# The state-space stage of a fused six-layer kernel, rebuilt: rows of B and C spread by DMA instead of by selection matmuls

## The chip, the cores and the metric

The kernel runs on one NeuronCore of a Trainium2 chip. The metric is the device time of one execution in microseconds. Before the change, three runs gave a median of 3223.78 us, from 3211.68 to 3230.22.

## The reference

A "macaron" stack of two blocks on x of (4, 512, 256), float32, each sublayer added to x after a layer norm: a routed feed-forward layer (8 experts, top 2), attention with 16 heads, the same feed-forward layer, a routed feed-forward layer with 64 experts, a state-space layer, and the 64-expert layer again. Only the state-space layer matters here. Its inner width is 512 channels (32 heads of 16), with 16 states for each channel:

```
zxbc = h @ in_proj_w.T            # z 512, x 128, B 128, C 512
dt = softplus(h @ dt_in_proj_w.T @ dt_proj_w.T + dt_proj_b)
x = silu(conv(repeat(x to 512 channels), 4 taps) + conv_b)
for each step in time:            # per channel p and state n
    h[p, n] = h[p, n] * exp(dt[p] * A[p, n]) + (dt[p] * x[p]) * B[group of p, n]
    y[p] = sum over n of h[p, n] * C[head of p, n]
out = ((y + D * x) * silu(z)) @ out_proj_w.T
```

## The kernel before

All activations lie with channels on the 128 partitions and time (512) on the free axis; xT holds x for 4 batches and 2 channel tiles. Six layers follow one another, F0A, attention, F0B, F1A, SSM, F1B. The five engine programs (SP, POOL, PE, ACT, DVE, each one function) are written out by hand and meet at semaphores. The feed-forward layers (unchanged) multiply in fp32r, with high and low parts split by ScalarE and VectorE; SP loads a weight record (line 344) and broadcasts a routing row from the DRAM tensor route_t to the partitions of each expert (line 354).

The state-space stage first normalises all four batches (`normalise_all`, lines 559 and 1029), projects B and the input of dt for all, splits B into high and low fp32r parts, and lets VectorE build the diagonal matrices of the convolution (line 1216). Then a loop over 4 batches with 4 jobs each. A **job** is a tile of 128 of the 512 channels; it has 16 **steps**, one for each state n, and each step is a whole scan over the 512 time positions:

- PE spreads row n of B to the 128 channels by a selection matrix (`sel_b`, two fp32r matmuls into PSUM), and row n of C by `sel_c` (two more), all through line 545.
- ACT computes the decay exp(A\*dt) (line 973) into one of four SBUF buffers.
- DVE multiplies dt\*x by the spread B (line 1268), scans over time (line 1274), and multiplies the state by the spread C (line 1261, one step late).
- POOL adds that product to y (line 509); it also makes dt\*x (497) and applies the gate (514).

Between the steps of one job stand the pieces of the next job: projections (line 749, banks 4 and 5, in the order dt, x, convolution, C, z), softplus in parts on ACT and DVE (lines 951 to 957, 1225 to 1237), and the output product of the job before (759, added to xT at 1245). The tables PE_AT, ACT_AT, POOL_AT and DVE_AT say at which step each piece stands. Loop counters are registers here, so projections of this stage may show without a shape. SP only moves the split rows of B to the partitions where the selection matmul wants them, eight copies for a batch (lines 385, 386).

Of the kernel before, what the change touches and what calls it, by code (L numbers as in the profile page):

```python
# [20 lines left out]
DECAYS = 4  # L21
# [9 lines left out]
def macaron_kernel(nc, a, out):  # L31
# [24 lines left out]
    OZ, OX, OB, OC = 0, DI, 2 * DI, 2 * DI + DXB  # L56
    WIN = OC + DI
    REC = 2 * KT * P + C
# [3 lines left out]
    with ExitStack() as ctx:  # L62
# [19 lines left out]
        bqh = sb("bqh", [2 * NST, JT, SEQ], F32R)  # L82
        bql = sb("bql", [2 * NST, JT, SEQ], F32R)
        sel_b = sb("sel_b", [2 * NST, NST, P], F32R)
        sel_c = sb("sel_c", [P, NST, P], F32R)
# [15 lines left out]
        NPAR = JT * (TAPS + 3 + NST) + E0  # L101
        params = sb("params", [P, NPAR])
        conv_w = params[:, 0:JT * TAPS].rearrange("p (j k) -> p j k", j=JT)
        conv_b, dt_b, d_skip = (params[:, JT * (TAPS + i):JT * (TAPS + i + 1)] for i in range(3))
        a_neg = params[:, JT * (TAPS + 3):JT * (TAPS + 3 + NST)].rearrange("p (j n) -> p j n", j=JT)
        bias0 = params[:, JT * (TAPS + 3 + NST):NPAR]
        iota0 = sb("iota0", [P, E0])
        epsc = sb("epsc", [P, 1])
        lg = sb("lg", [P, NT, R1])
# [15 lines left out]
        XPAD = SEQ + TAPS - 1  # L125
        ARENA = RING * XPAD + (NBATCH * KT + 6 * RING + DECAYS + 3) * SEQ
        arena = sb("arena", [P, ARENA])


        wts = [sq[:, c, 1, :] for c in range(RING)]  # L130
# [23 lines left out]

        zg, o = region(0, RING, SEQ)
        xpad, o = region(o, RING, XPAD)
# [5 lines left out]
        da, o = region(o, DECAYS, SEQ)  # L162
        bx, o = region(o, RING, SEQ)
        hst, o = region(o, RING, SEQ)
        hc, o = region(o, RING, SEQ)
        assert att_end <= o
        xns, o = region(o, NBATCH, KT, SEQ)
        assert o == ARENA

        convd = sq[:, :, :, :].rearrange("p r k s -> p (r k s)").rearrange("p (g n) -> p g n", n=P)  # L170
        dtx = xpad[:, :, TAPS - 1:XPAD]


        bh_all = xnh[:, :, :, :].rearrange("p r k s -> p (r k) s")
        bl_all = xnl[:, :, :, :].rearrange("p r k s -> p (r k) s")
        dt_in = xn[:, :, :, :].rearrange("p r k s -> p (r k) s")
# [58 lines left out]
        b_ready = sem("b_ready")  # L235
        b_hi = sem("b_hi")
        b_lo = sem("b_lo")
        dt_in_ready = sem("dt_in_ready")
        dt_in_kept = sem("dt_in_kept")
        bq_in = [sem(f"bq_in{j}") for j in range(JT)]  # L240
        proj_ready = sem("proj_ready")
        proj_taken = sem("proj_taken")
        diagonals = sem("diagonals")
        dt_abs = sem("dt_abs")
        dt_exp = sem("dt_exp")
        dt_one = sem("dt_one")
        dt_lost = sem("dt_lost")
        dt_log = sem("dt_log")
# [4 lines left out]
        c_lo = sem("c_lo")  # L253
        b_spread = sem("b_spread")
        c_spread = sem("c_spread")
# [4 lines left out]
        y_added = sem("y_added")  # L260
# [14 lines left out]
        NEARLY = 5 + 8  # L275
        NCONST = 24
# [27 lines left out]
        def x_before(layer):  # L304

            return KT * NBATCH * layer + (KT * (NBATCH * (JT - 1) + 1) if layer > SSM else 0)

        JOBS = 5
        PROJ_BANK = (4, 5, 4, 5, 4)
        PARTS = (1, KT, TAPS, KT, KT)  # L310
        JOB_NAMES = ("dt", "x", "conv", "C", "z")


        PE_AT = {"dt": 0, "x": 1, "put": 3, "conv": 5, "C": 10, "z": 13}
        ACT_AT = {"skip": 2, "dt": 3, "x": 5, "log": 7, "conv": 12, "C": 12, "z": 15}
        POOL_AT = {"dtx": 13}
        DVE_AT = {"add": 5, "one": 6, "sum": 8, "done": 9, "C": 12}
        STEPS = JT * NST
# [3 lines left out]
        def _(sp):  # L322
# [58 lines left out]
            def ssm():  # L381

                def move_b(b, j):
                    rows = slice(2 * NST * j, 2 * NST * (j + 1))
                    sp.dma_start(bqh[:, j, :].bitcast(F32), bh_all[rows, b, :].bitcast(F32)).then_inc(bq_in[j], 16)
                    sp.dma_start(bql[:, j, :].bitcast(F32), bl_all[rows, b, :].bitcast(F32)).then_inc(bq_in[j], 16)

                sp.wait_ge(b_lo, 1)
                for j in range(JT):
                    move_b(0, j)  # L390
                sp.wait_ge(b_lo, NBATCH)
                with sp.Fori(0, NBATCH - 1) as b:
                    for j in range(JT):

                        sp.wait_ge(bx_done, STEPS * b + NST * (j + 1) + RING)
                        sp.sem_inc(past_sp, 1)
                        move_b(b + 1, j)
# [29 lines left out]
        def _(pool):  # L427
# [8 lines left out]
            selt = arena[:, 8192:8192 + NST * P]  # L436
            selt_b = arena[:, 8192 + NST * P:8192 + 2 * NST * P]
            link(pool.memset(ones[:], 1.0 / C))
            link(pool.memset(epsc[:], EPS))
            link(pool.memset(ident[:], 0.0))  # L440
# [16 lines left out]
            link(pool.memset(selt, 0.0))  # L457
            link(pool.affine_select(out=selt.rearrange("p (n h m) -> p n h m", n=NST, h=HPT),
                                    in_=selt.rearrange("p (n h m) -> p n h m", n=NST, h=HPT),
                                    compare_op=ALU.not_equal, fill=1.0, base=0,  # L460
                                    pattern=[[1, NST], [NST, HPT], [0, NST]], channel_multiplier=-1))
            link(pool.tensor_copy(sel_c[:, :, :].rearrange("p n m -> p (n m)"), selt))
            link(pool.memset(selt_b, 0.0))
            link(pool.affine_select(out=selt_b.rearrange("p (n h m) -> p n h m", n=NST, h=2),
                                    in_=selt_b.rearrange("p (n h m) -> p n h m", n=NST, h=2),
                                    compare_op=ALU.not_equal, fill=1.0, base=0,
                                    pattern=[[1, NST], [NST, 2], [0, 64]], channel_multiplier=-1))
            link(pool.tensor_copy(sel_b[:, :, :].rearrange("p n m -> p (n m)"), selt_b[0:2 * NST, :]))
# [3 lines left out]
            pool.sem_inc(y_added, RING)  # L472
            pool.sem_inc(y_gated, 1)
# [17 lines left out]
            def ssm():  # L491

                def times_x(N, r):

                    pool.wait_ge(proj_taken, JOBS * N + 3 + RING)
                    pool.wait_ge(dt_done, N + 1)
                    pool.tensor_tensor(dtx[:, r, :], dt[:, r, :], xact[:, r, :], ALU.mult).then_inc(dtx_done, 1)

                times_x(0, 0)
                with pool.Fori(0, NBATCH) as b:  # L500
                    for j in range(JT):
                        J, r = JT * b + j, j % RING

                        pool.wait_ge(skip_set, J + 1)
                        for n in range(NST):
                            s = STEPS * b + NST * j + n
# [3 lines left out]
                            if n == POOL_AT["dtx"]:  # L510
                                times_x(J + 1, (j + 1) % RING)

# [22 lines left out]
        def _(pe):  # L535
# [184 lines left out]
            def ssm():  # L720
# [10 lines left out]
                def project(N, m, b, j, part):  # L731

                    if part == 0:
                        pe.wait_ge(proj_taken, JOBS * N + max(m, 1) + 1)
                        if m == 0:
                            pe.wait_ge(dt_in_kept, NBATCH)
# [632 lines left out]
```

## Time and profile before

| | |
|---|---|
| median of three runs | 3223.78 us (3211.68 to 3230.22) |
| the profiled execution | 3216.41 us |
| its span, first to last instruction | 3214.7 us |
| busy share of PE, DVE, ACT, POOL | 92, 58, 39, 34% |
| mean granted TensorE clock | 0.891 |
| DMA | 184.52 MB, mean 57 GB/s |

The page gives busy time by engine, the span in 40 slices of 80.4 us each, and groups of instructions by line. A busy PE is not PE at its peak. A group's idle time is what its engine stood before it, with what ended it.

### The profile page before, as it was taken

What the parts mean: (1) busy time and instruction counts of PE and PEld (TensorE: products, weight loads), DVE (VectorE), ACT (ScalarE), POOL (GpSimd) and SP (SyncE); (2) the same over time, 40 slices, a digit from 0 to 9 for tenths busy, and PEclk for the clock granted to TensorE, in tenths of its full rate; (3) what the DMA queues carried; (4) which work ended last, traced back from release to release, by engine and by line L of the source; (5) the groups of instructions that cost most, each with busy time, mean ns of one, the idle gap of its engine ahead of it and who ended that gap; (6) DMA issues with size and microseconds to landing.
All of it is one profiled execution on the core that took longest, in us unless ns stands there. A gap on an engine that the chain in (4) does not pass through costs nothing. (4 is left out here: it accounts for less than half of the span.)

```text
span 3214.7 us, 36967 instructions
## 1 busy us (share of the span) xinstructions
PE 2949.0 (92%) x11642; PEld 2041.8 (64%) x11642; DVE 1858.9 (58%) x2950; ACT 1248.9 (39%) x2160; POOL 1081.9 (34%) x697
## 2 busy tenths in 40 slices
PE   7989899999899899989998798989898879998998
PEld 5867578777677678868884333333333348886887
DVE  3444556555444534444443999888989954444444
ACT  3333433333343333333334544444445433333333
POOL 3312000000122123313330676666777723331332
PEclk8989999999899999989998867676877779998999
DMA  4322000000323144423330000000000013332333
GB/s 142 98 81 80 1 1 0 0 0 0 87 75 104 59 116 114 114 69 110 111 114 18 2 4 2 3 2 4 2 4 0 0 46 110 111 114 72 113 110 103
DMA packets 62776, 184.52 MB, mean 57 GB/s; under 512 B 10368, under 2 KB 10752, under 8 KB 62544
## 3 DMA queue, kind: packets, MB, share of 16 engines
q1 hardware_dynamic: 62672, 183.45, 19.7%
q14 instruction: 78, 0.64, 0.1%
q8 instruction: 26, 0.43, 0.1%
HBM read 178.01 MB, written 3.31 MB: 56 GB/s over the span
## 5 line engine op out<-in xcount | busy, mean ns | idle before, releaser
L545 PE MATMUL ps<-xnh,wslot 128*128 128x512 f32 x3008 | 1022.5, 402 | 47.6 <-ACT arena L838 47.6
L479 POOL TENSOR_TENSOR arena<-arena 128x512 f32<-128x512 f32 x376 | 484.1, 1288 | 1540.5 <-issue 565.6
L1127 DVE TENSOR_TENSOR iwl<-arena,iwh 128x512 fp32r<-128x512 f32 x376 | 260.4, 693 | 822.3 <-ACT iwh L843 822.3
L545 PEld LDWEIGHTS ps<-xnh,wslot 128*128 128x128 f32 x3008 | 584.7, 194 | 178.1 <-ACT arena L838 29.1
L843 ACT ACTIVATE iwh<-arena 128x512 fp32r<-128x512 f32 x376 | 237.8, 632 | 1014.4 <-POOL arena L479 1005.0
L509 POOL TENSOR_TENSOR arena<-arena 128x512 f32<-128x512 f32 x256 | 530.3, 2071 | 244.0 <-DVE arena L1261 241.7
L545 PE MATMUL ps<-xnl,wslot 128*128 128x512 f32 x1504 | 601.3, 400 | 0.0
L606 PE MATMUL ps<-iwh,wslot 128*128 128x512 f32 x1504 | 533.4, 397 | 13.8 <-DVE iwl L1127 13.6
L606 PEld LDWEIGHTS ps<-iwh,wslot 128*128 128x128 f32 x1504 | 283.0, 188 | 100.9 <-DVE iwl L1127 36.2
L545 PEld LDWEIGHTS ps<-xnl,wslot 128*128 128x128 f32 x1504 | 293.1, 195 | 61.2
L1274 DVE TENSOR_TENSOR_SCAN arena<-arena 128x512 f32<-128x512 f32 x256 | 330.4, 1291 | 0.6
L1122 DVE TENSOR_TENSOR arena<-arena,ps 128x512 f32<-128x512 f32 x376 | 257.0, 684 | 102.2 <-PE ps L545 65.3
L606 PE MATMUL ps<-iwl,wslot 128*128 128x512 f32 x752 | 294.5, 392 | 0.0
L545 PE MATMUL ps<-iwh,sel_c 128*128 128x512 f32 x256 | 162.4, 635 | 94.3 <-DVE arena L1261 92.3
L545 PEld LDWEIGHTS ps<-bqh,sel_b 32*128 32x128 f32 x256 | 59.1, 231 | 265.3 <-issue 206.7
L1268 DVE TENSOR_TENSOR arena<-arena,ps 128x512 f32<-128x512 f32 x256 | 172.3, 673 | 83.2 <-PE ps L545 73.7
L838 ACT ACTIVATE arena<-ps 128x512 f32<-128x512 f32 x376 | 218.3, 581 | 1.4 <-PE ps L545 1.3
L901 ACT ACTIVATE arena<-ps,nb 128x128 f32<-128x128 f32 (+3 forms) x256 | 133.3, 524 | 218.6 <-DVE nb L1180 218.6
L973 ACT ACTIVATE arena<-arena,params 128x512 f32<-128x512 f32 x256 | 172.3, 715 | 82.5 <-DVE arena L1274 81.8
L545 PEld LDWEIGHTS ps<-iwh,sel_c 128*128 128x128 f32 x256 | 59.4, 232 | 226.3 <-DVE arena L1261 154.1
L680 PE MATMUL ps<-arena 128*128 128x384 f32 (+3 forms) x512 | 187.6, 469 | 4.8 <-ACT arena L901 2.8
L1115 DVE TENSOR_TENSOR wslot<-wraw,wslot 128x768 fp32r<-128x768 f32 x188 | 181.3, 965 | 18.5 <-ACT wslot L850 10.4
(159 smaller groups left out, 3547.4 us busy)
## 6 DMA issues: line engine op xcount, KB each, us to landing
arena<-route_t SPq DMA_DIRECT2D x328, 256.0 KB, 3.9
wraw<-in_rec SPq DMA_DIRECT2D x188, 384.0 KB, 3.5
arena<-route_t SPq DMA_DIRECT2D x8, 448.0 KB, 3.6
arena<-route_t SPq DMA_DIRECT2D x8, 384.0 KB, 3.3
arena<-route_t SPq DMA_DIRECT2D x8, 320.0 KB, 4.9
xT<-in_x SPq DMA_DIRECT2D x2, 1024.0 KB, 7.8
out<-xT SPq DMA_DIRECT2D x4, 512.0 KB, 3.9
w_in<-in_w_in SPq DMA_DIRECT2D x1, 1664.0 KB, 9.9
```

The costliest lines, as they stand in the source:

```text
L479: pool.tensor_tensor(iw[:, c, :], prod[:, c, :], wbc[:, r, c, :], ALU.mult).then_inc(weighted, 1)
L509: pool.tensor_tensor(xact[:, r, :], xact[:, r, :], hc[:, n % RING, :], ALU.add).then_inc(y_added, 1)
L545: last = pe.matmul(bank, w, v, start=start and n == 0, stop=stop and n == len(pairs) - 1)
L606: last = pe.matmul(ps[:, 2 * c + k, :], w, v, start=start and n == 0, stop=stop and n == 2, skip_group_check=True)
L680: pe.matmul(ps[:, 4 + u % RING, at * P:(at + n) * P], qT[:, h // HPT, i * P:i * P + P], kpad[:, h % HPT, 0:n * P], start=True, stop=False)
L838: act.activation(gact[:, c, :], ps[:, 4 + c, :], ACT.Silu).then_inc(silu_done, 1)
L843: act.activation(iwh[:, c, :], iw[:, c, :], ACT.Copy).then_inc(hid_hi, 1)
L973: act.activation(da[:, n % DECAYS, :], dt[:, r, :], ACT.Exp, scale=a_neg[:, j, n:n + 1]).then_inc(decay_ready, 1)
L1115: dve.tensor_tensor(wslot[:, g % WSLOTS, 1, :], wraw[:, g % RAWS, :], wslot[:, g % WSLOTS, 0, :], ALU.subtract).then_inc(w_lo, 1)
L1122: dve.tensor_tensor(prod[:, c, :], gact[:, c, :], ps[:, 6 + c, :], ALU.mult).then_inc(prod_done, 1)
L1127: dve.tensor_tensor(iwl[:, c, :], iw[:, c, :], iwh[:, c, :], ALU.subtract).then_inc(hid_lo, 1)
L1274: dve.tensor_tensor_scan(hst[:, q, :], da[:, n % DECAYS, :], bx[:, q, :], 0.0, ALU.mult, ALU.add).then_inc(scanned, 1)
```

## The change

Only the state-space stage and its constants change.

- B and C are plain fp32. ACT copies the projected 128 rows to SBUF, SP stores them to DRAM (`b_rows`, `c_rows`), and loads them back with a step of 0 over partitions: for a pair of states 2 loads to 64 partitions each (`bb`) and 8 loads to 16 partitions each (`cb`), each partition getting 4 KB. Three slots of each (BSLOTS).
- Steps go in pairs: one product (VectorE, both operands in SBUF, dt\*x broadcast over the two), one scan over 1024 elements, whose first column of decays is 0 to part the two states, one product with C on POOL.
- ACT writes the decays to PSUM banks 0 to 3.
- PE sums over the states by an fp32 matmul with the identity into bank 4, after a first one with diag(D) (`skipd`) on the activated x. The gate is one product of VectorE from PSUM.
- The convolution is one matmul: SP copies the projected x four times, shifted, to four groups of 32 partitions (`turn_taps`), against a host-made matrix (`convd`).
- Batches are normalised one at a time, batch b+1 during batch b: centring on VectorE, scaling on POOL. Parts of softplus move from VectorE to ACT and POOL. dt\*x is a product of VectorE into SBUF.
- The output product is taken once for each batch, 4 channel tiles summed in PSUM.
- The selection matrices and their making on POOL go. All loops of the stage are written out in place of register loops.

```diff
-DECAYS = 4
+BSLOTS = 3
...
@@ sync
-                def move_b(b, j):
...
+                def turn_taps(N):
+                    b, j = divmod(N, JT)
+                    sp.wait_ge(proj_taken, NTH["x", b])
+                    if N >= RING:
+                        sp.wait_ge(proj_ready, NTH["conv", N - RING])
+                    sp.sem_inc(past_sp, 1)
+                    for k in range(TAPS):
+                        late = TAPS - 1 - k
+                        sp.dma_start(xtap[GROUP * k:GROUP * (k + 1), N % RING, late:SEQ],
+                                     xrow[GROUP * j:GROUP * (j + 1), b % RING, 0:SEQ - late]).then_inc(xtap_in[N % RING], 16)
...
+                def load_pair(J, p):
+                    b, j = divmod(J, JT)
+                    q, r = PAIRED * J + p, (PAIRED * J + p) % BSLOTS
+                    if p == 0:
+                        sp.wait_ge(c_stored, 16 * (J + 1))
+                        if j == 0:
+                            sp.wait_ge(b_stored, 16 * (b + 1))
+                    if q >= BSLOTS:
+                        sp.wait_ge(bx_done, q - BSLOTS + 1)
+                    sp.sem_inc(past_sp, 1)
+                    for h in range(2):
+                        row = (2 * j + h) * NST + 2 * p
+                        src = b_rows[b, row:row + 2, :].rearrange("n s -> (n s)").unsqueeze(0)
+                        sp.dma_start(bb[64 * h:64 * h + 64, r, :, :].rearrange("p n s -> p (n s)"),
+                                     src.broadcast_to([64, 2 * SEQ])).then_inc(bb_in[r], 16)
+                    if q >= BSLOTS:
+                        sp.wait_ge(hc_done, q - BSLOTS + 1)
+                    sp.sem_inc(past_sp, 1)
+                    for h in range(HPT):
+                        row = h * NST + 2 * p
+                        src = c_rows[J, row:row + 2, :].rearrange("n s -> (n s)").unsqueeze(0)
+                        sp.dma_start(cb[HD * h:HD * (h + 1), r, :, :].rearrange("p n s -> p (n s)"),
+                                     src.broadcast_to([HD, 2 * SEQ])).then_inc(cb_in[r], 16)
+
+                store_b(0)
+                turn_taps(0)
+                store_c(0)
+                for J in range(JB):
+                    if J + 1 < JB:
+                        turn_taps(J + 1)
+                    for p in range(PAIRED):
+                        load_pair(J, p)
...
@@ gpsimd
-            link(pool.memset(selt, 0.0))
...
+                        pool.wait_ge(scanned, q + 1)
+                        pool.wait_ge(cb_in[q % BSLOTS], 16 * HPT * (q // BSLOTS + 1))
+                        if q >= RING:
+                            pool.wait_ge(summed, q - RING + 1)
+                        pool.tensor_tensor(hc[:, q % RING, :, :], hst[:, q % RING, :, :], cb[:, q % BSLOTS, :, :],
+                                           ALU.mult).then_inc(hc_done, 1)
...
@@ tensor
+                def total(q):
+                    J, p = divmod(q, PAIRED)
+                    if p == 0:
+                        skip(J)
+                    pe.wait_ge(hc_done, q + 1)
+                    for i in range(2):
+                        last = pe.matmul(ps[:, Y_BANK, :], ident[:], hc[:, q % RING, i, :], start=False,
+                                         stop=p == PAIRED - 1 and i == 1, skip_group_check=True)
+                    last.then_inc(summed, 1)
...
+                for J in range(JB):
+                    at = job_slots(J)
+                    for p in range(PAIRED):
+                        if p in at:
+                            project(*at[p])
+                        if PAIRED * J + p >= 2:
+                            total(PAIRED * J + p - 2)
...
@@ scalar
+                square(0)
+                rstd(0)
+                for kind in ("B", "x", "dt_in"):
+                    keep(kind, 0)
+                exp_abs(0)
                 log_one(0)
+                keep("C", 0)
+                conv(0)
+                gate(0)
...
+                        if q >= RING:
+                            act.wait_ge(scanned, q - RING + 1)
+                        for i in range(2):
+                            n = 2 * p + i
+                            last = act.activation(ps[:, 2 * (q % RING) + i, 1:SEQ], dt[:, J % RING, 1:SEQ], ACT.Exp,
+                                                  scale=a_neg[:, j, n:n + 1])
+                        last.then_inc(decay_ready, 1)
...
@@ vector
+                def times_b(q):
+                    r = q % BSLOTS
+                    if q % PAIRED == 0:
+                        dve.wait_ge(dtx_done, q // PAIRED + 1)
+                    dve.wait_ge(bb_in[r], 32 * (q // BSLOTS + 1))
+                    if q >= BSLOTS:
+                        dve.wait_ge(scanned, q - BSLOTS + 1)
+                    dve.tensor_tensor(bx[:, r, :, :], dtx.unsqueeze(1).broadcast_to([P, 2, SEQ]), bb[:, r, :, :],
+                                      ALU.mult).then_inc(bx_done, 1)
...
+                        if q + 1 < PAIRED * JB:
+                            times_b(q + 1)
+                        if p == 1 and J:
+                            gate_y(J - 1)
+                        if j == 0 and b and p in (3, 4):
+                            add_out(b - 1, p - 3)
+                        if p == 3 and j == 1 and b + 1 < NBATCH:
+                            centre_one(b + 1)
+                        scan(q)
```

## Rows read from the trace of the kernel before

**Rows 1.** Slices of the page; windows view of the loop (busy times, clock, DMA)

```profile
PEld 5867578777677678868884333333333348886887
DVE  3444556555444534444443999888989954444444
...
1771.00:2594.00 823.00, 720.35 (x1428) 303.67 (x1428) 735.91 (x881) 383.55 (x497) 577.49 (x289) 0.72 0.01 2
```

**Rows 2.** The timeline at the stage's end (start, duration, instruction, idle before)

```profile
2598.56 0.69 DVE L1245 TENSOR_TENSOR xT<-ps,xT 128x512 f32<-128x512 f32 x1 [1.02 <-PE ps L759]
```

**Rows 3.** The timeline at the start of the stage

```profile
1709.10 2.48 DVE L1154 SCALAR_TENSOR_TENSOR xT<-ps,xT 128x512 f32<-128x512 f32 x4 [1.28 <-PE ps L606]
...
1720.54 1.45 ACT L822 ACTIVATE sq<-ps,epsc 128x512 f32<-128x512 f32 x2
1721.11 3.60 PE L545 MATMUL ps<-xT,ones 128*128 128x512 f32 x8
...
1771.23 1.26 POOL L497 TENSOR_TENSOR arena<-arena 128x512 f32<-128x512 f32 x1 [65.80 <-DVE arena L1237]
```

**Rows 4.** Groups by line within the loop (xcount, busy us, mean ns, idle before)

```profile
L509 POOL TENSOR_TENSOR arena<-arena 128x512 f32<-128x512 f32 x256 | 530.3, 2071 | 244.0 <-DVE arena L1261 241.7
L1274 DVE TENSOR_TENSOR_SCAN arena<-arena 128x512 f32<-128x512 f32 x256 | 330.4, 1291 | 0.6
L1261 DVE TENSOR_TENSOR arena<-arena,ps 128x512 f32<-128x512 f32 x256 | 173.7, 678 | 0.5
L973 ACT ACTIVATE arena<-arena,params 128x512 f32<-128x512 f32 x256 | 172.3, 715 | 82.5 <-DVE arena L1274 81.8
L1268 DVE TENSOR_TENSOR arena<-arena,ps 128x512 f32<-128x512 f32 x256 | 172.3, 673 | 83.2 <-PE ps L545 73.7 <-issue 7.7 <-POOL arena L497 1.6
L973 ACT ACT_TABLE_LOAD x48 | 61.6, 1283 | 0.9
```

**Rows 5.** Windows view of two jobs; timeline of a projection at the low clock

```profile
2185.40:2241.40 56.00, 53.02 (x93) 22.24 (x92) 45.21 (x56) 23.95 (x32) 35.35 (x18) 0.60 0.01 3
2241.40:2286.80 45.40, 35.20 (x92) 14.99 (x90) 45.30 (x56) 24.40 (x33) 34.84 (x17) 0.96 0.01 3
```

```profile
1776.92 1.91 PE L749 MATMUL ps<-arena,w_in 128*128 x2
```

**Rows 6.** Durations by line, ns min/median/max: POOL's addition, VectorE's softplus step

```profile
L509 POOL TENSOR_TENSOR arena<-arena x256: 1263/2124/2188, 1776.0 to 2592.3; 128x512 f32<-128x512 f32 x128
...
L1225 DVE TENSOR_SCALAR arena<-arena x17: 428/1432/1439, 1767.7 to 2560.5; 128x512 f32<-128x512 f32 x17
```

**Rows 7.** SP's queue in the timeline, and the page's DMA issues (KB, us to landing)

```profile
8.15 0.43 SPq L405 DMA_DIRECT2D w_in<-in_w_in  x1
...
9.58 0.43 SPq L405 DMA_DIRECT2D w_out<-in_w_out  x1
...
69.30 0.80 SPq L354 DMA_DIRECT2D arena<-route_t  x2
...
1741.49 0.62 SPq L385 DMA_DIRECT2D bqh<-xnh  x1
...
1745.95 0.59 SPq L386 DMA_DIRECT2D bql<-xnl  x1
...
2639.16 1.08 SPq L354 DMA_DIRECT2D arena<-route_t  x2
...
arena<-route_t SPq DMA_DIRECT2D x328, 256.0 KB, 3.9
```

**Rows 8.** Windows view: loads to 16, 112, twice 64 partitions (last: share, GB/s)

```profile
70.25:70.50 0.25, 0.25 (x3) 0.21 (x2) 0.25 (x1) 0.25 (x1) 0.00 (x0) 1.00 1.12 262
...
87.50:87.75 0.25, 0.25 (x3) 0.21 (x2) 0.25 (x1) 0.01 (x1) 0.00 (x0) 1.00 1.13 426
...
2641.00:2641.50 0.50, 0.50 (x3) 0.40 (x2) 0.50 (x2) 0.00 (x0) 0.00 (x0) 0.50 1.00 270
```

**Rows 9.** The timeline of POOL at the kernel's start

```profile
47.69 1.26 POOL L479 TENSOR_TENSOR arena<-arena 128x512 f32<-128x512 f32 x1 [29.80 <-DMA arena<-route_t]
```

More of the change, by code:

```diff
@@ L304, in x_before, with job_slots @@
         def x_before(layer):
[L306 to L318, printed above, removed]
+            return KT * NBATCH * layer
+        JB = NBATCH * JT
+        PREFIX = [("mean", 0), ("var", 0), ("B", 0), ("x", 0), ("dt_in", 0), ("dt", 0), ("C", 0), ("conv", 0), ("z", 0)]
+        def job_slots(J):
+            b, j = divmod(J, JT)
+            at = {}
+            if J + 1 < JB:
+                at = {0: ("dt", J + 1), 1: ("C", J + 1), 4: ("conv", J + 1), 5: ("z", J + 1)}
+            if j == 0 and b:
+                at[2], at[3] = ("out0", b - 1), ("out1", b - 1)
+            if b + 1 < NBATCH:
+                if j == 1:
+                    at[2], at[6] = ("mean", b + 1), ("var", b + 1)
+                if j == 2:
+                    at[2], at[3] = ("x", b + 1), ("dt_in", b + 1)
+                if j == 3:
+                    at[2] = ("B", b + 1)
+            return at
+        ORDER = PREFIX + [job for J in range(JB) for _, job in sorted(job_slots(J).items())]
+        ORDER += [("out0", NBATCH - 1), ("out1", NBATCH - 1)]
+        BANK = {job: (6, 7, 4, 5)[m % 4] if m < len(PREFIX) else 6 + m % 2 for m, job in enumerate(ORDER)}
+        TAKEN_BY_ACT = [job for job in ORDER if job[0] in ("B", "x", "dt_in", "dt", "C", "conv", "z")]
+        NTH = {job: i + 1 for i, job in enumerate(TAKEN_BY_ACT)}
+        Y_BANK = 4
+        SSM_R = SSM * NBATCH
         @block.sync
@@ L381, in ssm @@
             def ssm():
-                def move_b(b, j):
[L384 to L397, printed above, removed]
+                sp.wait_ge(logits_ready, (ROUTED[F1A] + 1) * NBATCH)
+                sp.wait_ge(xn_lo, (ROUTED[F1A] + 1) * NBATCH)
+                sp.dma_start(convd, a["convd"]).then_inc(ssm_loaded, 16)
+                sp.dma_start(skipd, a["skipd"]).then_inc(ssm_loaded, 16)
@@ L537, in _ @@
             pe.sem_inc(down_done, RING)
-            pe.sem_inc(c_spread, RING)
             pe.sem_inc(route_turned, 1)
@@ L790, in ssm, with bank_free @@
-                for k in range(KT):
-                    put_out(NBATCH * JT, 0, k)
-                pe.wait_ge(proj_taken, JOBS * (NBATCH * JT + 1) + RING)
+                def bank_free(job):
+                    kind, key = job
+                    if kind == "mean":
+                        pe.wait_ge(centred, KT * (SSM_R + key + 1))
+                    elif kind == "var":
+                        pe.wait_ge(log_done, SSM_R + key + 1)
+                    elif kind in ("out0", "out1"):
+                        pe.wait_ge(x_updated, x_before(SSM) + KT * key + int(kind[3]) + 2)
+                    else:
+                        pe.wait_ge(proj_taken, NTH[job])
@@ new lines, in ssm @@
+                pe.wait_ge(ssm_loaded, 32)
+                for job in PREFIX:
+                    project(*job)
+                for J in range(JB):
+                    at = job_slots(J)
+                    for p in range(PAIRED):
+                        if p in at:
+                            project(*at[p])
+                        if PAIRED * J + p >= 2:
+                            total(PAIRED * J + p - 2)
+                total(PAIRED * JB - 2)
+                total(PAIRED * JB - 1)
@@ L1011, in _ @@
             dve.sem_inc(route_ready, 1)
-            dve.sem_inc(bx_done, RING)
-            dve.sem_inc(hc_done, RING)
-            dve.sem_inc(scanned, DECAYS)
             def centre(layer, b, cs, into=None):
@@ L1289, in _ @@
+                gate_y(JB - 1)
+                for k in range(KT):
+                    add_out(NBATCH - 1, k)
             for g in range(AHEAD):
```

498 lines of the change are left out of this document (239 added, 259 removed).

## The prediction, made before any run of the changed kernel

> **What bounds the kernel now.** I read the page first: PE is busy for 92% of the span, but over ten slices past the middle its weight loads fall to 3 tenths and VectorE rises to 8 or 9 [rows 1]. That is the state-space stage. From the end of the feed-forward layer in front to the last addition to xT it takes 1709.1 to 2599.2, 890 us [rows 2, 3]; the rest of the kernel isn't touched. Its loop of 256 steps fills 823 us, 51.4 us for a job of 16 steps [rows 1].
>
> The groups by line show what a step is: on VectorE B times dt\*x 673, the scan 1291, C times h 678 ns, on POOL the addition to y 2071 ns, on PE four fp32r matmuls [rows 4]. VectorE is 89% busy and PE 88% [rows 1], and VectorE's idle time before its first product is mostly for PE (73.7 us). With the clock at 0.96 a job takes 45.4 us, at 0.60 it takes 56.0 [rows 5]: now VectorE ends last, now PE.
>
> **The change, part by part.** A pair of steps is now 10 DMAs, 2 decays, a product and a scan over 1024 elements on VectorE, a product on POOL, and 2 fp32 matmuls. I work out each engine for one job (8 pairs); the slowest sets the loop.
>
> VectorE: the product 0.67 + 0.53 (512 more elements at the rate of 512 in 0.53, the row less its fixed part) = 1.2, the scan 1.22 + 1.07 = 2.3; neighbours overlap by 0.08. 8 x 3.35 = 26.8, with dt\*x, the gate, and a quarter of two centrings and two additions 2.1: 29 us.
>
> ScalarE: 16 x 0.71 for decays, nine operations of at most 0.72, four table loads of 1.28 instead of six, a quarter of a normalisation: 25 us [rows 4]. Hidden.
>
> POOL: a product of 512 takes 1.26 when alone [rows 3], so 1024 take at most 2.5: 8 x 2.5 + 3 x 1.26 + 0.6 = 24.4 us. No row shows 1024 elements on POOL; the lower end, if half of a product of 512 were fixed cost, is 1.9.
>
> PE: an fp32 product of 512 columns is two records, 0.43 us apart at full clock (eight in 3.60, the last of which runs on a little) and about twice that at the low one (two in 1.91) [rows 3, 5]. A job has 16 identity products, 1 skip, 6 projections and 18/4 of the batch's work: 27.5 x 0.86 = 24 us at 2.4 GHz and 47 to 49 at 1.2. In the loop of before the mean clock is 0.72 [rows 1], so PE stood at the low level for over half of it. PE's work per job is as large as before (64 fp32r records at 0.24 and some 13 fp32 products are 26 us), so I expect the same mix.
>
> SP: 8 x 10 loads, 4 for the taps, 1 store, and a fourth of another: 85 issues. This queue is nearly empty before (32 DMAs in the stage). Two loads to 64 partitions take 1.08 us of it. The 8 loads to 16 partitions have no row of their own kind in series; the nearest are 16 + 112 partitions, 0.80 for two, four loads that start 0.475 apart, and eight SBUF to SBUF copies of 32 partitions that start 0.637 apart [rows 7]. The ends are 0.38 and 0.637; I take 0.475. A pair is 1.14 + 8 x 0.475 + 0.1 for its waits = 5.04, a job 40.3 + 4 x 0.637 + 0.5 + 0.3 = **43.6 us**. This is the slowest at full clock. The waits on SP (bx_done and hc_done of three pairs back) have loads queued behind them: load, product (1.2), scan (2.3), POOL (2.5) and the landing (3.9 [rows 7]) fit in two pairs and a bit, so they cost nothing while a pair takes over 4.5 us.
>
> Bytes: 1.05 MB a pair. Two 64-partition loads ran at 270 GB/s with the engines full [rows 8], so 3.9 us, inside 5.04.
>
> The shared port: a DVE instruction of one SBUF source takes 0.43 when POOL is idle and 1.43 in the loop, and POOL's addition of 1.26 takes 2.12 beside the scan [rows 6]: one waits until the other is done. After the change the scan reads its decays from PSUM and only bx from SBUF, but the product dtx x bb has two SBUF sources. So POOL (24.4) and these products (10.3) exclude each other, 34.7 us a job, under 43.6; but order matters. If POOL's product has started when bb lands, the product on VectorE waits up to 2.5 us; worked pair by pair, scan ends slip by 0.9 each time until VectorE comes first, then POOL is 1.2 late and SP's wait for hc_done costs 1.5. That is 1.5 in about four pairs, 2.5 to 3 us a job: 46. The Trainium skill ("SBUF — State Buffer", the part on its doors) states that VectorE with two SBUF inputs and a reading GpSimd lock each other out for a whole instruction. By that rule the scan would be free of POOL from now on, the product not, and 46 stands; with no lock at all a job would be 43.6 at full clock, and the total some 20 us less.
>
> Job: 46 at full clock, 49 at the low one (PE), mean 47.5. Loop 16 x 47.5 = 760.
>
> Front of the stage: before, 1709.1 to 1771.2, because four batches are normalised first [rows 3]. After, only batch 0: mean 1.9, centring 1.3 (behind VectorE's additions, to 1713.3), square 1.1, variance 1.9, logarithm and exponential with their tables 3.9, POOL 2.5, four projections with their copies 6.8, softplus 5.7 (C's copy stands behind it on ScalarE), store and landing 2.9, and 1 for the hand-overs: 1739, 30 us. Tail: landing, two scans, POOL, sum, gate, output product and addition: 3.9 + 5.6 + 2.5 + 1.9 + 0.7 + about 0.7: 15 us. POOL's constants (12.4 us) go too, at nothing: POOL idles for 29.8 us behind them [rows 9].
>
> Sum: 30 + 760 + 15 = 805 instead of 890, so 85 off. The profiled execution took 3216.4 (span 3214.7); 3216.4 - 85 = **3131 us**. The median of the three runs is 3223.8, 0.2% above it; I keep 3131.
>
> **The rivals.**
> 1. The small loads issue faster (0.38 to 0.42) and the clock stays up: a job falls to about 40, held by the ring of three and the port. 30 + 640 + 15 = 685, total 3011. For it: 16 + 112 in 0.80. Against: the identity products at low clock.
> 2. **Slower: SP.** Every issue costs 0.637 like the copies of 32 partitions, since they too come one behind the other. A pair is 6.47, a job 55, 880 + 45 = 925: 3251. It decides against the change from a mean issue of about 0.60 (job of 52.8). For it: it is the only long chain of small DMAs in the trace. Against: loads from HBM show 0.475.
> 3. POOL wins the port every time: 2.6 + 1.2 + 2.2 = 6.0 a pair, with POOL's other work 52 a job: 3203, no change.
> 4. Small loads are short of write ports. 16 packets of 4 KB to 16 partitions ran in a quarter of a microsecond at 262 GB/s [rows 8], which speaks against it; but this is one DMA, no stream. The fastest window, of a load to 112 partitions, shows 426 GB/s [rows 8]; if 16 partitions got a quarter of that and 64 half, 64 KB would take 0.6 us and 256 KB 1.2: a pair would take 7.2, a job 61, and the total 3347. Half of that excess (neighbouring loads go to different partitions and can overlap) is a job of 52, no change. The Trainium skill ("SBUF — State Buffer", Door 1) has the rule: bandwidth goes by how many of 16 ports the partitions reach, 8 for the lower 64, 4 for a block of 16.
> 5. That it doesn't do what it says: no row can tell; the matmuls that spread B and C, two of three products on VectorE and the addition chain are gone by the diff.
>
> **How the numbers follow.** Forecast (job of 43 to 51.9) 0.50, first rival 0.20, second 0.17, third 0.05, fourth 0.08. A measurement of this kernel tells 0.5%, 16 us, from no change: faster means under 3208, a job under 52.3. Faster is then the forecast and the first, 0.70; the same 0.10 (most of the third and the low ends of the second and fourth), slower 0.20. The range 3010 to 3265 reaches from the first rival to the second with its tail, and leaves out some 0.08 at each end.
>
> **What would show it.** SP's issues back to back all through the stage, 0.45 to 0.5 us for a load to 16 partitions; SP's waits few; POOL's product at 2.4 to 2.6 or up to 3.7 where it met a product of VectorE; scans at 2.3 and not longer; the loop starting near 1740; PE at clocks of 0.6 to 0.8 with 85% busy. Wrong if scans or the product on POOL show a longer own time, if SP mostly waits (then ring or port bounds), or if PE's wait for hc_done is short everywhere (then PE bounds).

## The result, and the profile after

The changed kernel takes 3119.72 us, median of four runs (3112.82 to 3121.75), beside 3220.98 for the kernel before on the same chip (3211.68 to 3230.22). The ratio is 0.9682, 95% interval 0.9649 to 0.9715: faster by 3.2%. The profiled execution took 3121.75 us (span 3119.7), 94.7 less than the profiled one of before.

First the page: busy times, slices (three of its lines, as in [rows 1] and the table of before), and the DMA issues of the stage with KB and us to landing.

```profile
PE 2683.9 (86%) x10992; PEld 1904.4 (61%) x10992; DVE 1661.7 (53%) x2331; ACT 1196.4 (38%) x2122; POOL 913.7 (29%) x588
...
PEld 5867578778586768876886222222222268876887
DVE  3444556556344444444444477787766744444444
...
DMA  4323000000232324333433788898888723433333
...
arena<-b_rows SPq DMA_DIRECT2D x256, 256.0 KB, 4.3
arena<-c_rows SPq DMA_DIRECT2D x1024, 64.0 KB, 3.4
```

The stage now fills ten slices in place of eleven. In them no compute engine is full: VectorE is at 7, DMA at 8. That leaves waits, or a queue whose issues the page doesn't count as busy. The timeline of SP's queue shows it (start, time for the group, instruction, number of issues):

```profile
1737.98 1.15 SPq L437 DMA_DIRECT2D arena<-b_rows  x2
1739.23 3.76 SPq L445 DMA_DIRECT2D arena<-c_rows  x8
1743.10 1.09 SPq L437 DMA_DIRECT2D arena<-b_rows  x2
1744.30 3.76 SPq L445 DMA_DIRECT2D arena<-c_rows  x8
1748.16 1.09 SPq L437 DMA_DIRECT2D arena<-b_rows  x2
```

Issue stands against issue. Eight loads to 16 partitions take 3.76 us, 0.47 each, and a pair takes 5.06. SP's wait for a free slot of C is short, in the view of waits over the stage (engine and line, released by: us in all, times, longest):

```profile
SPq L441 <- POOL arena L573: 48.5, 45, 2.6
```

The windows of three jobs and of the whole loop (PE, PEld, VectorE, ScalarE and POOL busy; clock, DMA share, GB/s), to be read beside [rows 5] and the last line of [rows 1]:

```profile
1780.99:1827.95 46.96, 30.52 (x53) 11.74 (x54) 36.64 (x21) 22.12 (x32) 25.01 (x12) 0.84 0.89 191
1827.95:1874.72 46.77, 27.98 (x57) 10.34 (x55) 35.19 (x19) 26.38 (x36) 30.21 (x14) 0.96 0.88 191
2251.24:2298.50 47.26, 29.43 (x50) 10.52 (x50) 32.82 (x19) 21.69 (x31) 26.45 (x12) 0.81 0.86 194
1738.00:2510.00 772.00, 494.25 (x859) 184.04 (x858) 561.77 (x306) 347.65 (x479) 416.47 (x180) 0.84 0.85 185
```

These jobs take 46.8 to 47.3 us, whether the clock is 0.81 or 0.96. Over the whole loop, from one job's copies for the taps to the next job's, it is 45.6 to 48.8 us, and the stretch with the lowest clock (0.72, from 1735.44 to 1780.99) is the shortest. Before, a job took 45.4 at 0.96 and 56.0 at 0.60 [rows 5]. The costliest groups of the loop, from the page (count, busy us, mean ns, idle before and what ended it), against [rows 4]:

```profile
L845 PE MATMUL ps<-arena,ident 128*128 128x512 f32 x512 | 322.1, 764 | 211.6 <-POOL arena L573 211.5
L573 POOL TENSOR_TENSOR arena<-arena 128x1024 f32<-128x1024 f32 x128 | 321.4, 2512 | 337.3 <-DVE arena L1327 323.0
...
L1318 DVE TENSOR_TENSOR arena<-arena 128x1024 f32<-128x1024 f32 x128 | 250.8, 1959 | 193.6 <-DMA arena<-b_rows 149.3
...
L1063 ACT ACTIVATE ps<-arena,params 128x511 f32<-128x511 f32 x256 | 166.2, 681 | 396.3 <-DVE arena L1327 396.3
...
L1327 DVE TENSOR_TENSOR_SCAN arena<-ps,arena 128x1024 f32<-128x1024 f32 x128 | 291.3, 2277 | 0.0
```

Follow the idle times upward: PE waits for POOL, POOL and ScalarE for VectorE's scan, VectorE for the landing of B, and B is late because SP issues it so late. And the two products by duration (min/median/max ns):

```profile
L1318 DVE TENSOR_TENSOR arena<-arena x128: 1190/1840/3406, 1743.1 to 2482.6; 128x1024 f32<-128x1024 f32 x128
L573 POOL TENSOR_TENSOR arena<-arena x128: 2336/2345/3434, 1751.9 to 2489.5; 128x1024 f32<-128x1024 f32 x128
```

The fastest product of VectorE takes 1.19, the mean 1.96: 128 x 0.77 is 98 us by which these instructions are longer. The mark of the stage's start (the last additions of the feed-forward layer in front, at 1709.10 before [rows 3]), the queue's last loads, and the stage's end [rows 2]:

```profile
1705.19 2.48 DVE L1242 SCALAR_TENSOR_TENSOR xT<-ps,xT 128x512 f32<-128x512 f32 x4 [1.18 <-PE ps L674]
...
2477.41 1.09 SPq L437 DMA_DIRECT2D arena<-b_rows  x2
2478.62 3.75 SPq L445 DMA_DIRECT2D arena<-c_rows  x8
...
2494.77 0.69 DVE L1335 TENSOR_TENSOR arena<-ps,arena 128x512 f32<-128x512 f32 x1 [5.51 <-PE ps L845]
...
2502.75 0.69 DVE L1340 TENSOR_TENSOR xT<-ps,xT 128x512 f32<-128x512 f32 x1 [2.74 <-PE ps L613]
```

The stage takes 798 us from mark to end (1705.2 to 2503.4), 92 less than before.

### The profile page after: what moved, and what is told of

It reads as the page before. It is cut to its first block and busy times, and to the rows that moved or that the text cites. A ratio compares the mean times of both kernels' runs of the same rounds, so it can differ in the third digit from the quotient of the medians.

```text
span 3119.7 us, 34366 instructions
## 1 busy us (share of the span) xinstructions
PE 2683.9 (86%) x10992; PEld 1904.4 (61%) x10992; DVE 1661.7 (53%) x2331; ACT 1196.4 (38%) x2122; POOL 913.7 (29%) x588
## 3 DMA queue, kind: packets, MB, share of 16 engines
q1 hardware_dynamic: 120624, 325.21, 41.6%
## 5 line engine op out<-in xcount | busy, mean ns | idle before, releaser
L613 PE MATMUL ps<-xnh,wslot 128*128 128x512 f32 x3008 | 1022.4, 402 | 45.4 <-ACT arena L906 45.4
L528 POOL TENSOR_TENSOR arena<-arena 128x512 f32<-128x512 f32 x376 | 484.0, 1287 | 1560.3 <-issue 567.1
L845 PE MATMUL ps<-arena,ident 128*128 128x512 f32 x512 | 322.1, 764 | 211.6 <-POOL arena L573 211.5
L573 POOL TENSOR_TENSOR arena<-arena 128x1024 f32<-128x1024 f32 x128 | 321.4, 2512 | 337.3 <-DVE arena L1327 323.0
L845 PEld LDWEIGHTS ps<-arena,ident 128*128 128x128 f32 x512 | 110.4, 232 | 408.4 <-POOL arena L573 304.8
L1318 DVE TENSOR_TENSOR arena<-arena 128x1024 f32<-128x1024 f32 x128 | 250.8, 1959 | 193.6 <-DMA arena<-b_rows 149.3
L1063 ACT ACTIVATE ps<-arena,params 128x511 f32<-128x511 f32 x256 | 166.2, 681 | 396.3 <-DVE arena L1327 396.3
L1210 DVE TENSOR_TENSOR arena<-arena,ps 128x512 f32<-128x512 f32 x376 | 257.0, 684 | 103.1 <-PE ps L613 66.7
L1327 DVE TENSOR_TENSOR_SCAN arena<-ps,arena 128x1024 f32<-128x1024 f32 x128 | 291.3, 2277 | 0.0
L918 ACT ACTIVATE wslot<-wraw 128x768 fp32r<-128x768 f32 x188 | 156.2, 831 | 7.5 <-DMA wraw<-in_rec 7.3
```

What stands on the lines that cost most here:

```text
L528: pool.tensor_tensor(iw[:, c, :], prod[:, c, :], wbc[:, r, c, :], ALU.mult).then_inc(weighted, 1)
L573: pool.tensor_tensor(hc[:, q % RING, :, :], hst[:, q % RING, :, :], cb[:, q % BSLOTS, :, :], ALU.mult).then_inc(hc_done, 1)
L613: last = pe.matmul(bank, w, v, start=start and n == 0, stop=stop and n == len(pairs) - 1)
L845: last = pe.matmul(ps[:, Y_BANK, :], ident[:], hc[:, q % RING, i, :], start=False, stop=p == PAIRED - 1 and i == 1, skip_group_check=True)
L1210: dve.tensor_tensor(prod[:, c, :], gact[:, c, :], ps[:, 6 + c, :], ALU.mult).then_inc(prod_done, 1)
L1318: dve.tensor_tensor(bx[:, r, :, :], dtx.unsqueeze(1).broadcast_to([P, 2, SEQ]), bb[:, r, :, :], ALU.mult).then_inc(bx_done, 1)
```

## The experiments

My theory after this: SP's issues set the loop (8 x 5.07 + 2.45 for the taps' four copies + 0.42 for the store = 43.4 of the 46.5 to 46.9 us of a job), its waits add 3 (48.5 / 16), and these waits come from the port shared by VectorE and POOL. The rivals: the bytes are the bound (the DMA share is 0.85), or the ring of three (the slots of B and C), or the clock. Medians and ranges are of four runs, of ten for the one with two more issues. Ratios are to the kernel before on the same chip. It took 3208 to 3215 us on the three chips of these runs and 3221 on that of the changed kernel, so a difference in us between kernels of different chips is uncertain by some 10. The names in brackets are those that the expectations use.

**dt\*x in PSUM (e1).** The product on VectorE then has one SBUF operand.

```diff
-        dtx, o = region(o, SEQ)
+        dtx = ps[:, 5, :]
```

> dt*x lies in PSUM bank 5 instead of SBUF; nothing else is changed. Theory (SP's issues bound, and on top SP waits 48.5 us in the loop for the product on POOL, which is late because it and VectorE's product of two SBUF sources lock each other out): the product of VectorE falls from 1.96 to about 1.2 mean, POOL's from 2.51 to 2.35, SP's wait to near nothing, a job from 46.9 to about 43.9, so 3120 - 16 x 3 = about 3072. Rival (the wait is the length of the ring of three slots with the landing, whatever the port does): the product of VectorE gets shorter but SP's wait stays at 35 us or more and the time at 3105 or above.

Measured: 3085.50 us (3082.41 to 3088.92), ratio 0.9571 (0.9511 to 0.9632), 34 us less than the changed kernel and 13 more than expected. The products by duration, and SP's wait:

```profile
L1318 DVE TENSOR_TENSOR arena<-ps,arena x128: 1223/1225/1227, 1741.1 to 2450.9; 128x1024 f32<-128x1024 f32 x128
L573 POOL TENSOR_TENSOR arena<-arena x128: 2339/2348/2715, 1749.9 to 2456.7; 128x1024 f32<-128x1024 f32 x128
```

```profile
SPq L441 <- POOL arena L573: 10.3, 13, 1.9
```

Not one of 128 products on VectorE is stretched any more; SP's waits fall by 38 us, and the stage ends 33 us earlier; a job, from first load to last over 16, falls from 46.5 to 44.6 (43.9 expected). So the lock between the two engines is real, and worth 34 us of the total, though 98 us of VectorE's time went into it: the rest is now spent waiting for B (the idle time before L1318 for the landing rises from 149.3 to 204.7 us).

**Half the bytes (e4).** Each load brings 2 KB in place of 4 to a partition, the issues stay ten; the scan runs over the same 1024 elements, but half of the states is left out (their B and C are zero).

```diff
-                        sp.dma_start(bb[64 * h:64 * h + 64, r, :, :].rearrange("p n s -> p (n s)"),
-                                     src.broadcast_to([64, 2 * SEQ])).then_inc(bb_in[r], 16)
+                        sp.dma_start(bb[64 * h:64 * h + 64, r, 0, :],
+                                     src[:, 0:SEQ].broadcast_to([64, SEQ])).then_inc(bb_in[r], 16)
...
-                        sp.dma_start(cb[HD * h:HD * (h + 1), r, :, :].rearrange("p n s -> p (n s)"),
-                                     src.broadcast_to([HD, 2 * SEQ])).then_inc(cb_in[r], 16)
+                        sp.dma_start(cb[HD * h:HD * (h + 1), r, 0, :],
+                                     src[:, 0:SEQ].broadcast_to([HD, SEQ])).then_inc(cb_in[r], 16)
```

> All ten loads of a pair are issued as before but bring 2 KB to a partition instead of 4 (the second state of each pair is multiplied by zeros, two extra memsets of 1.7 us each at the start; this leaves out half of the states). Theory (issues bound): SP's issues take the same 5.07 us a pair, landings get 1 to 1.5 us shorter, a part of SP's wait of 48.5 us goes; total 3080 to 3120. Rival (bytes or ports bound): the job falls to 40 or less, total below 3015.

Measured: 3096.24 us (3095.56 to 3096.75), ratio 0.9607 (0.9546 to 0.9668): 23 us less. The window of the loop, first of the changed kernel, then of this one:

```profile
1738.00:2300.00 562.00, 356.79 (x631) 133.26 (x630) 419.19 (x224) 271.91 (x373) 315.20 (x137) 0.85 0.88 192
```

```profile
1738.00:2300.00 562.00, 373.62 (x651) 141.00 (x649) 429.42 (x230) 284.22 (x392) 329.98 (x142) 0.83 0.38 106
```

The DMA share falls from 0.88 to 0.38 and little comes of it. The issues bound the loop, not the bytes. SP's waits fall here too, from 48.5 to 17.4 us, with dt\*x still in SBUF: they hang on the landings (2.9 us for B in place of 4.3) as well as on the lock, and my theory, which gave them to the lock alone, is too narrow.

**Two more issues (e7)**, the same bytes, beside dt\*x in PSUM: the last two loads of C are cut in two.

```diff
-                        sp.dma_start(cb[HD * h:HD * (h + 1), r, :, :].rearrange("p n s -> p (n s)"),
-                                     src.broadcast_to([HD, 2 * SEQ])).then_inc(cb_in[r], 16)
+                        for n in range(2 if h >= HPT - 2 else 1):
+                            part = slice(n * SEQ, (n + 1) * SEQ) if h >= HPT - 2 else slice(0, 2 * SEQ)
+                            sp.dma_start(cb[HD * h:HD * (h + 1), r, :, :].rearrange("p n s -> p (n s)")[:, part],
+                                         src[:, part].broadcast_to([HD, part.stop - part.start])).then_inc(cb_in[r], 16)
```

> e1 (dt*x in PSUM, time 3086) with the last two loads of C cut into two DMAs of 2 KB to a partition each: 12 issues a pair instead of 10, the same bytes. Theory (issues bound, 0.46 us each): 128 x 2 x 0.46 = 118 us more, less up to 10 us of waits: 3190 to 3205. Rival (bytes bound): within 20 us of 3086.

Measured: 3201.30 us (3191.24 to 3203.76), ratio 0.9950 (0.9930 to 0.9969). That is 116 us over the kernel with dt\*x in PSUM alone, for 256 more issues: 0.45 us an issue. SP has no wait left in the stage. This is the other side of my forecast made visible: with twelve issues a pair nearly the whole gain of the change is gone, though PE is only 63% busy (355.65 of 562.00 us) and DMA 74%. What is shown is a price for each DMA: no run issues a part of them from another engine's queue, so whether that price is SP's own or would be paid there too stays open.

**One DMA for the eight loads of C**, with dt\*x in SBUF (e2), then in PSUM as well (e3).

```diff
-                    for h in range(HPT):
-                        row = h * NST + 2 * p
-                        src = c_rows[J, row:row + 2, :].rearrange("n s -> (n s)").unsqueeze(0)
-                        sp.dma_start(cb[HD * h:HD * (h + 1), r, :, :].rearrange("p n s -> p (n s)"),
-                                     src.broadcast_to([HD, 2 * SEQ])).then_inc(cb_in[r], 16)
+                    src = c_rows[J, :, :].rearrange("(h n) s -> h n s", h=HPT)[:, 2 * p:2 * p + 2, :].rearrange("h n s -> h (n s)")
+                    sp.dma_start(cb[:, r, :, :].rearrange("p n s -> p (n s)"),
+                                 src.unsqueeze(1).broadcast_to([HPT, HD, 2 * SEQ])).then_inc(cb_in[r], 16)
```

> The eight loads of C for a pair are one DMA with the same 128 rows of 4 KB; dt*x stays in SBUF. Theory (SP's issues bound): SP needs about 1.8 us a pair instead of 5.07, the bound moves to the port, the ring or the bytes (3.9 us a pair at 270 GB/s; by the share of 0.85 at 5.9 us a pair, 5.0), a job falls to 36 to 41, total 2950 to 3030. Rival (bytes or ports of the DMA bound, or PE): the job stays above 44 and the time above 3075.

> Both edits: one DMA for C and dt*x in PSUM. Theory: neither issues nor port are left; VectorE needs 3.4 us a pair, POOL 2.5, PE 24 to 49 us a job by its clock, the bytes 3.9 to 5.0 us a pair, so a job of 32 to 40 and a total of 2890 to 3010, below e2 by what the port costs there (10 to 60 us). Rival (the port costs nothing once issues are gone, bytes bound): the same time as e2 within 10 us.

Measured: 3175.93 us (3168.99 to 3191.79), ratio 0.9867 (0.9797 to 0.9937), and 3153.34 us (3142.60 to 3166.99), ratio 0.9785 (0.9714 to 0.9856). Both miss by over 140 us: seven issues fewer, and the kernel is slower. SP's queue and the loop's window in the first of them:

```profile
2105.47 0.62 SPq L443 DMA_DIRECT2D arena<-c_rows  x1
2106.19 2.21 SPq L437 DMA_DIRECT2D arena<-b_rows  x2
2111.18 0.62 SPq L443 DMA_DIRECT2D arena<-c_rows  x1
```

```profile
1738.00:2300.00 562.00, 348.91 (x585) 129.36 (x583) 359.32 (x207) 250.54 (x345) 273.61 (x126) 0.81 0.73 177
```

The issue is cheap now (0.62), but SP waits 462 us for slots (up to 2480), and B lands 7.5 us (median) after its issue. For the single load of C the page gives no landing. The semaphore's events in the same trace do: each of the 128 loads raises it nine times, where each load of the changed kernel raises its own 16 times. The first of the nine comes 1.1 us after the issue, the second 7.1, the last 9.5 (medians). The bytes run at 177 GB/s with a mean share of 0.73: engines are free while loads are late. The packets say why. The queue moved 120624 in the changed kernel and 105264 in this one. Seven DMAs fewer in 128 pairs should take off 7 x 128 x 16 = 14336, if each ends with one small packet from each of 16 engines; it is 15360, and 128 x 8 more is what it makes if the DMA of C ends with 8. Nine events fit it too, as eight ends and an early one. So I took this load to run on 8 of the 16 engines, because its source has 8 heads as its outermost dimension. The Trainium skill ("DMA: Bandwidth & Descriptors", the section on why a DMA increments its semaphore by 16) has that rule: the largest number up to 16 that divides the slowest dimension of both sides is the number of engines used. Packets, events and landing agree with it; the next runs test it.

**Two DMAs for C, 16 at the head of the source.** The host permutes the 512 channels so that within each 64 partitions the repeat (16) lies outside the head (4). First dt\*x in SBUF (e5), then in PSUM (e6).

```diff
+                    for g in range(2):
+                        src = c_rows[J, :, :].rearrange("(h n) s -> h n s", h=HPT)[4 * g:4 * g + 4, 2 * p:2 * p + 2, :].rearrange("h n s -> h (n s)")
+                        sp.dma_start(cb[64 * g:64 * g + 64, r, :, :].rearrange("p n s -> p (n s)"),
+                                     src.unsqueeze(0).broadcast_to([HD, 4, 2 * SEQ])).then_inc(cb_in[r], 16)
...
+    at = np.arange(di).reshape(di // P, 2, 4, 16).transpose(0, 1, 3, 2).reshape(-1)
+    z = z[at]
```

> e2 again without its flaw: the 16 channels of a head are interleaved over 64 partitions (a permutation of the weights' rows on the host), so C comes in two DMAs to 64 partitions whose outermost source dimension is 16 and not 8; dt*x stays in SBUF. SP needs about 2.4 us a pair. Theory (SP's issues bound the changed kernel, and e2 was slow because one DMA with 8 at its head ran on 8 of the 16 DMA engines): landings of B stay at 4 to 5 us, a job falls from 46.9 to 40 to 44 (port and ring next), total 3010 to 3075. Rival (16 partitions at a time or one DMA makes no difference; the loop of waits through the ring bounds as soon as SP is free): landings of 6 us or more and 3120 or above, as in e2.

> e5 with dt*x in PSUM. Theory: no port and no issues; bound by bytes (0.87 of 5.6 us a pair in e1 is 4.9 us, a job of 40, total 3010) or, if packets are faster when SP sends them in larger DMAs, by ring and VectorE (a job of 30 to 36, total 2880 to 2960). Rival (ring of three slots with the landing): a job of 42 or more, total above 3040, with SP waiting for the product on POOL or VectorE in every pair.

Measured: 3048.69 us (3042.11 to 3054.13), ratio 0.9475 (0.9431 to 0.9519), and 2981.31 us (2980.17 to 2989.18), ratio 0.9262 (0.9223 to 0.9302). The packets are 108336 in both: 12288 = 6 x 128 x 16 fewer, 16 for each DMA. Landings of B and C are 5.3 and 4.4 us (5.4 and 4.5 in the second) where the kernel with the single load had 7.5 and 9.5. The first time is in the range of the theory (B's landing a little above its 4 to 5); the second falls between its two cases (3010, or 2880 to 2960). dt\*x in PSUM is now worth 67 us, twice as much as beside ten issues. I take the reason to be that the slack under which the lock hid has gone with the issues, but no run shows that, and beside the late single load it was worth only 23 (3175.93 to 3153.34). SP waits again, for the product on POOL, and the DMA share of the loop is 0.94:

```profile
SPq L441 <- POOL arena L572: 233.3, 114, 6.3
```

```profile
1738.00:2300.00 562.00, 398.13 (x766) 151.41 (x767) 417.41 (x272) 327.50 (x451) 334.00 (x165) 0.91 0.94 233
```

**The same with half the bytes (e8)**, half of the states left out as above, asks whether bytes bound this version. The loads of B are halved as above, those of C so:

```diff
-                        sp.dma_start(cb[64 * g:64 * g + 64, r, :, :].rearrange("p n s -> p (n s)"),
-                                     src.unsqueeze(0).broadcast_to([HD, 4, 2 * SEQ])).then_inc(cb_in[r], 16)
+                        sp.dma_start(cb[64 * g:64 * g + 64, r, 0, :],
+                                     src.unsqueeze(0).broadcast_to([HD, 4, SEQ])).then_inc(cb_in[r], 16)
```

> e6 with half the bytes (2 KB to a partition, the second state of each pair is multiplied by zeros, so half of the states is left out). If e6 is bound by bytes, this falls by 5 us a job or more, to 2870 to 2950, where VectorE (29 us a job), PE at its low clock or the ring bound. If e6 is bound by ring and landing, it falls by the shorter landing only (about 1.3 us in two pairs, 5 us a job at most). If e6 is bound by VectorE or PE, it stays.

Measured: 2905.27 us (2900.80 to 2910.26), ratio 0.9023 (0.8982 to 0.9064), 76 us less, 4.75 us a job. Landings fall to 3.1 and 2.9 us, the share to 0.44, and SP still waits 152.9 us for slots (97 times). That is at the limit of 5 us a job that I had put down for ring and landing together, and the time also lies in the range that I had given to bytes, so this run doesn't decide between them. With the DMA engines mostly free SP still waits, so the ring of three, and the chain load, product, scan, product that runs through it, seems to set a part; how much of the 76 us is bytes and how much shorter landings is not separated here. A ring of four, the direct test, wasn't tried: the arena has 48 rows of 512 and the changed kernel uses all of them.

**One DMA for B and one for C, with 64 and 16 at the head (e9).** This is the direct test of the single load's cause, since it goes to 128 partitions in one DMA as that one did. The lines marked + and - are against the kernel with two DMAs and dt\*x in PSUM, of which the loads taken out aren't shown.

```diff
+                    src = b_rows[b, :, :].rearrange("(h n) s -> h n s", n=NST)[2 * j:2 * j + 2, 2 * p:2 * p + 2, :].rearrange("h n s -> h (n s)")
+                    sp.dma_start(bb[:, r, :, :].rearrange("p n s -> p (n s)"),
+                                 src.unsqueeze(0).broadcast_to([64, 2, 2 * SEQ])).then_inc(bb_in[r], 16)
...
+                    sp.dma_start(cb[:, r, :, :].rearrange("p n s -> p (n s)"),
+                                 src.unsqueeze(0).broadcast_to([HD, HPT, 2 * SEQ])).then_inc(cb_in[r], 16)
...
-    at = np.arange(di).reshape(di // P, 2, 4, 16).transpose(0, 1, 3, 2).reshape(-1)
+    at = np.arange(di).reshape(di // P, 2, 4, 16).transpose(0, 3, 2, 1).reshape(-1)
+    cw = cw.reshape(di // P, 2, 4, 16, -1).transpose(0, 2, 1, 3, 4).reshape(cw.shape)
```

> A pair takes 2 DMAs of 512 KB each, one for B and one for C, to all 128 partitions, dt*x in PSUM. The channels of a tile lie so that the source of B is (64 repeats, 2 groups, 4 KB) and that of C (16 repeats, 8 heads, 4 KB): 64 and 16 at the head instead of the 8 heads of the earlier single load of C. Theory (a load whose source has 8 at its head is spread over 8 of the 16 DMA engines, and that alone made the single load of C late): landing 4 to 6 us for both, DMA share above 0.90 in the loop, 2930 to 3010 us, as with four DMAs (2981). Rival (one DMA to all 128 partitions lands late whatever its order, by its size or by the one queue entry): landing of C 9 us or more, over 3100 us, as in the kernel with a single load of C and dt*x in PSUM (3153).

Measured: 2954.56 us (2952.36 to 2955.36), ratio 0.9199 (0.9149 to 0.9249), the fastest of all that compute the whole. Its DMA issues from 1760 to 2300 (count, KB, median us to landing), and the window of the loop:

```profile
arena<-c_rows SPq DMA_DIRECT2D x119, 512.0 KB, 5.3
arena<-b_rows SPq DMA_DIRECT2D x119, 512.0 KB, 5.9
```

```profile
1738.00:2300.00 562.00, 417.21 (x798) 160.85 (x797) 440.99 (x288) 337.58 (x466) 351.95 (x173) 0.89 0.88 246
```

The size of the single load was not to blame: 512 KB lands in 5.3 us with 16 at the head of its source, in 9.5 with 8, and its semaphore is raised 16 times for each load again, not nine. The packets are 104240, 16384 = 8 x 128 x 16 fewer than in the changed kernel, so again 16 for each DMA. The expected DMA share (above 0.90) came out at 0.88. The permutation also changes the order in which the rows of the source are read (eight in turn, in place of each one 16 times); no run parts that from the number of engines.

## Why the prediction was right, and the one term that was not

Forecast 3131, measured 3119.7; the stage was to take 805 us and took 798 (1705.2 to 2503.4).

- **The bound.** SP's queue as the slowest engine at full clock: right. Issues back to back, no compute engine full, bytes halved for 23 us, two more issues for 116.
- **The price of an issue.** 0.475 for a load to 16 partitions, taken between 0.38 and 0.637: measured 0.47. No row had a stream of such loads, so that it fits this well is in part luck. A pair was to take 5.04 and takes 5.06; the four copies of the taps 2.55, measured 2.45. This one choice between ends carried the forecast. At 0.60 each the change would have been no change, and the kernel with 12 issues shows that state.
- **The front: short by 3, the tail: short by 6.** The loop was to begin at 1739 and its first load stands at 1737.98, but that is luck: the stage's mark stands at 1705.19 in place of 1709.1, so the front took 32.8 us and not 30. Why the layers ahead ended 3.9 us earlier is open; in the traces of the nine other kernels, with nearly the same code ahead, the mark stands anywhere from 1701.3 to 1709.5. The last load is issued at 2482.37, and from there to 2503.4 are 21 us, not 15: the sum had one output product and one addition, while the batch's last output product is 16 records for two channel tiles of xT, and its two additions end 8 us after the gate.
- **VectorE and POOL.** Product 1.2 and scan 2.3: measured 1.19 and 2.28. POOL's product at most 2.5: 2.35 when alone. Decays 0.71: 0.68.
- **The port.** I gave it 2.5 to 3 us a job, 43.6 to 46, and put the case of no lock at some 20 us of the total less than the forecast. Taking one operand to PSUM gave 34 us, 2.1 a job; SP's waits measured 3.0 a job. The mechanism was right and the size a job nearly so, with the landing as a second part of those waits.
- **The low clock: wrong.** The step was "49 at the low one (PE), mean 47.5", with the mix of before (0.72). The clock in the loop is 0.84, PE is busy for 64% of it, and a job takes 46.96 at 0.84, 46.77 at 0.96 and 47.26 at 0.81. PE never became the bound; I had priced 27.5 fp32 products at the low level for a whole job, while the records of these jobs hold 28 to 31 us of PE. Why the clock stood higher than before isn't shown; PE was busy for 88% of the loop then. SP's stretch from first load to last is 744.4 us, 46.5 a job, where I had 47.5, so the term made the forecast 16 us too high. Against it stand the 6 of the tail and the 3 of the front. Outside the stage the kernel was 3 us shorter, 3.9 ahead of it less 0.8 behind. Together that is the 10 us by which the profiled execution missed (3131 against 3121.75); terms of both signs made it so small.
- **Bytes.** 3.9 us in a pair of 5.04 was to mean a share of 0.77; it is 0.88 at 192 GB/s. That looked like a second bound and isn't one, by the run with half of them.
- **The rivals.** The first wanted issues at 0.38 to 0.42: 3011 was not reached by the change, but a kernel with fewer issues and no port lock goes past it, with PE's clock at 0.89 to 0.91. The second's 0.637 was not the price of a load to 16 partitions; the copies inside SBUF cost 0.61, a load to 64 or 128 partitions 0.5 to 0.6. The third (POOL wins the port every time) would show all of VectorE's products stretched; the median is 1.84, the worst 3.41. The fourth, write ports, is refuted by 0.47 us for each 64 KB to 16 partitions in an unbroken stream, which is 139 GB/s for those alone.

## What to carry to other kernels

When work moves from a compute engine to loads, count the issues as you count instructions: here some 0.5 us each, ten a pair, made an engine that no busy share shows the bound of the loop, and two DMAs a pair with a source ordered for all engines, with dt\*x in PSUM, gave 165 us more (3119.7 to 2954.6; by the ratios, each on its own chip, some 155). When you merge small loads, look at what stands at the head of the source: with 8 the merged load landed so late that the kernel got slower, with 16 and 64 merging paid. What a second fix is worth depends on the first: dt\*x in PSUM gave 34 us beside ten issues, 67 beside four, 23 beside the late single load.

## What the runs showed of the hardware

- A DMA of 512 KB to 128 partitions landed 9.5 us after its issue with 8 at the head of its source, 5.3 with 16; the 256 KB loads beside it went from 7.5 to 5.3 with two DMAs for C.
- A DMA's end shows in the count of packets and of semaphore events: 16 of each, or 8 packets and nine events where it had 8 at its head.
- Eight loads to 16 partitions were issued in 3.75 to 3.8 us with 4 KB to a partition, and at the same 0.47 each with 2 KB.
- The DMA share is no measure of what is left: 0.88 at 192 GB/s with ten loads a pair and 0.88 at 246 GB/s with two.
- A VectorE product of 1024 with both operands in SBUF took 1.19 to 3.41 us beside POOL's product; with one in PSUM 1.22 to 1.23, without exception in 128. POOL's own maximum fell from 3.43 to 2.72.
- A scan of 1024 took 2.28 us where one of 512 took 1.29 on average in the loop of before [rows 4].
